# First attention of a graph network: value groups, TensorE without a loop, and the last two steps of a head's sums on GpSimd; a copy of the sweep one batch later

**Profile.** How to read it: one execution, slowest core, us unless ns; L and a number is a source line. 1 busy time by engine, 2 the same in 40 slices (tenths; PEclk the granted TensorE clock), 3 DMA queues, 4 the chain that set the end, 5 groups by cost and what they waited for, 6 DMA issues and landing times. The chain is left out here.

```text
span 1846.5 us, 54389 instructions
## 1 busy us (share of the span) xinstructions
PE 1584.3 (86%) x22195; PEld 1461.6 (79%) x22195; DVE 1386.2 (75%) x2300; ACT 1273.2 (69%) x2036; POOL 892.6 (48%) x530
## 2 busy tenths in 40 slices
PE   5699999995599994888898888866997999999995
PEld 2699999995488773877787777756997899999995
DVE  7899899981578874999999999976886454445445
ACT  1466699974455544988998889855775666666665
POOL 1889899930045544889889888923000000000000
PEclk8899999996799996999999999978998999999998
DMA  1200000000212236011101110011000000000001
GB/s 65 51 10 9 9 10 10 9 5 10 63 42 68 70 86 116 8 47 42 45 9 43 46 28 27 7 39 41 29 15 2 22 21 1 4 4 1 18 1 57
DMA packets 65094, 54.85 MB, mean 30 GB/s; under 512 B 16088, under 2 KB 58809, under 8 KB 64753
## 3 DMA queue, kind: packets, MB, share of 16 engines
q1 hardware_dynamic: 61527, 48.87, 9.9%
q0 software_dynamic: 3328, 2.56, 0.7%
HBM read 39.58 MB, written 11.83 MB: 28 GB/s over the span
## 5 line engine op out<-in xcount | busy, mean ns | idle before, releaser
L2842 PE MATMUL sage_acc<-sage_cr,sage_hl 128*128 128x448 f32 x1750 | 376.4, 370 | 11.3 <-DVE sage_hl L2958 11.3
L2842 PEld LDWEIGHTS sage_acc<-sage_cr,sage_hl 128*128 128x128 f32 x1750 | 324.3, 189 | 35.4 <-DVE sage_hl L2958 11.5
L490 POOL DMA_INDIRECT z_room<-records,e_rows x100 | 307.8, 3078 | 77.8 <-POOLq L138 39.7
L2656 PE MATMUL branch_acc<-z_room,branch_mask 128*128 128x102 bf16 (+1 forms) x5000 | 293.4, 213 | 57.9 <-DVE branch_mask L2585 42.4
L2868 ACT ACTIVATE sage_cr<-k_C 128x896 fp32r<-128x896 bf16 x250 | 235.2, 944 | 138.1 <-PE sage_acc L2842 133.3
L2591 DVE TENSOR_TENSOR branch_mask<-branch_mask,k_C 128x3126 bf16<-128x3126 bf16 x160 | 303.3, 1929 | 32.9 <-ACT branch_mask L2559 31.6
L2656 PEld LDWEIGHTS branch_acc<-z_room,branch_mask 128*128 128x128 bf16 (+1 forms) x5000 | 253.8, 100 | 80.7 <-DVE branch_mask L2585 45.7
L2928 DVE CAST sage_cr<-k_C 128x896 fp32r<-128x896 bf16 x250 | 127.8, 512 | 197.9 <-PE sage_acc L2842 197.9
L2559 ACT ACTIVATE branch_mask<-z_room 128x3126 bf16<-128x3126 f32 x80 | 225.0, 2889 | 30.3 <-PE branch_acc L2656 21.2
L2559 ACT ACTIVATE branch_mask<-branch_row,z_room 128x3126 bf16<-128x3126 f32 x80 | 225.2, 2889 | 26.0 <-PE branch_acc L2656 24.6
L2798 POOL TENSOR_TENSOR sage_xr<-sage_xr,sage_b 128x640 f32<-128x640 f32 x5 | 7.8, 1579 | 461.5 <-DMA sage_xr<-x 461.5
(11 more groups left out here) (340 smaller groups left out, 3094.1 us busy)
## 6 DMA issues: line engine op xcount, KB each, us to landing
l_v<-in_edge_attr SPq DMA_DIRECT2D x75, 96.0 KB, 1.9
z_room<-dst_row SPq DMA_DIRECT2D x12, 384.0 KB, 6.5
branch_row<-dst_row SPq DMA_DIRECT2D x12, 384.0 KB, 6.4
x<-l_x SPq DMA_DIRECT2D x10, 320.0 KB, 4.2
link<-table SPq DMA_DIRECT2D x8, 212.5 KB
z_room<-dst_row SPq DMA_DIRECT2D x4, 411.0 KB, 7.1
branch_row<-dst_row SPq DMA_DIRECT2D x4, 411.0 KB
z_room<-records,e_rows POOLq DMA_INDIRECT x100
```

What stands on the lines that cost most here:

```text
L490: pool.indirect_dma_start(slab[:, t % 2, j * ROW:(j + 1) * ROW, :].rearrange("p e f -> p (e f)"), None, k.records, bass.IndirectOffsetOnAx ...
L2656: ins = pe.matmul(block_of(e, t)[0:wide.stop - wide.start], mask[:, slot(e, s), wide], v[:, s, 0:2, :, :].rearrange("p x r c -> p (x r c)" ...
L2842: ins = pe.matmul(acc[:, bank, 0:hi - lo], hl[:, part, g % RING, :], cr[:, n % CR_SLOTS, lo - first:hi - first], start=g == 0 and part == ...
```

**Old kernel.**

- Median of 3 runs: 1853.11 us (1848.16 to 1854.4)
- Profiled execution, its own time: 1848.31 us, span 1846.5 us, mean granted clock 0.939
- PE / PEld busy: 1584.3 us (86%) / 1461.6 us (79%)
- DVE / ACT / POOL busy: 1386.2 us (75%) / 1273.2 us (69%) / 892.6 us (48%)
- Largest group of the sweep on ACT, L591: 392 instructions, 162.1 us
- Attention, L2591 DVE: 160 instructions, 303.3 us, mean 1929 ns
- Attention, L2656 PE: 5000 instructions, 293.4 us
- Attention, L2617 and L2620 DVE, seven heads each: 8.3 us and 4.8 us

**Computes.**

```python
# layer 0
neigh = segment_sum(h[edge_src] * edge_val[:, None], edge_dst, num_segments=N_NODES)
x = (1.0 + eps) * h + neigh
...
# layer 2: gat_conv, first with heads=8, out_c=16
xh = (x @ W).reshape(N, heads, out_c)
a_src = sum(xh * att_src, axis=-1)
a_dst = sum(xh * att_dst, axis=-1)
alpha = leaky_relu(a_src[src] + a_dst[dst], 0.2)
m = segment_max(alpha, dst, num_segments=N)
e = exp(alpha - m[dst])
s = segment_sum(e, dst, num_segments=N)
coef = e / s[dst]
out = segment_sum(xh[src] * coef[:, :, None], dst, num_segments=N)
```

**Patch.** In the sweep the contraction goes into batches 2, 4 and 6 of a tile instead of 1 to 6 (three larger shares), and VectorE copies its result out in batch 1 of the tile after instead of batch 0.

In the first attention GpSimd makes the values in three groups, of 7, 9 and 9 source tiles, instead of five of 5. GpSimd's and TensorE's loops over heads are written out. For all heads but the last, the multiplication of the reduced sums by the target's shares and the addition of the two halves go from VectorE to GpSimd, where they stand ahead of the next head's last value group. At source tile 0 TensorE multiplies the masks of its own three banks before it waits for the shared banks. `low` moves from a tile of its own into the room.

```diff
--- before.py
+++ after.py
@@ -93,7 +93,7 @@
 EQ = 12
 EP = (1 + 3) * FE
 DEGREES = ((0, 12, 2), (12, 18, 1), (18, 21, 1), (21, TILES, 0))
-V_PARTS = tuple((lo, lo + PERIOD) for lo in range(0, TILES, PERIOD))
+V_PARTS = ((0, 7), (7, 16), (16, TILES))
 
 
 W_AT = GROUPS * EP * EQ
@@ -449,11 +449,11 @@
 
         def contracted_in(t):
 
-            return range(1, 7) if t < TILES - 2 else range(1)
+            return (2, 4, 6) if t < TILES - 2 else (0,)
 
         def put_out(t, b):
 
-            if 1 < t < TILES - 1 and b == 0:
+            if 1 < t < TILES - 1 and b == 1:
                 return t - 2
             return t - 1 if t >= TILES - 2 and b == 3 else None
 
@@ -636,7 +636,7 @@
                 for t, b in order:
                     windows(t, b)
                     if t and b in contracted_in(t):
-                        contract(t - 1, b - contracted_in(t)[0], len(contracted_in(t)))
+                        contract(t - 1, contracted_in(t).index(b), len(contracted_in(t)))
                     if b == 3 and t + 1 < TILES:
                         turn(t + 1)
                 contract(TILES - 1, 0, 1)
@@ -2404,12 +2404,13 @@
         row = (k.roomf[:, ROOM_COLS - LIVE:ROOM_COLS], m.sb("row", [P, LIVE], F32))
         mask = m.sb("mask", [P, MASKS, LIVE], BF16)
         v_cols = TILES * 9 * w1
-        assert ATT + -(-v_cols // 2) <= SUMS_AT
+        assert ATT + -(-v_cols // 2) + TILES // PERIOD * heads <= SUMS_AT
         v = (k.roomf[:, ATT:ATT + -(-v_cols // 2)].bitcast(BF16)[:, 0:v_cols]
              .rearrange("p (t x r c) -> p t x r c", x=3, r=3, c=w1))
-        rest = m.sb("rest", [P, V_PARTS[0][1], 2, w1], F32)
+        rest = m.sb("rest", [P, max(hi - lo for lo, hi in V_PARTS), 2, w1], F32)
         tab = k.link[:, 0:TILES * w1].rearrange("p (t c) -> p t c", c=w1)
-        low = m.sb("low", [P, TILES // PERIOD, heads], F32)
+        low_at = ATT + -(-v_cols // 2)
+        low = (k.roomf[:, low_at:low_at + TILES // PERIOD * heads].rearrange("p (s h) -> p s h", h=heads))
         assert nc.sbuf_base <= k.link_at
         acc = m.ps("acc", [P, 8, BANK])
         row_in = [[m.sem(f"row_in{e}{x}") for x in range(len(CHUNKS))] for e in (0, 1)]
@@ -2513,25 +2514,38 @@
             def _(pool):
                 with on_path(pool, k, None):
                     pool.wait_ge(parts_ready, 1)
-                    with pool.Fori(0, heads) as h:
-                        link = Chain(pool, v_chain, h * (len(V_PARTS) * 6))
+                    shares = g.att[:, 2:4, :].rearrange("p x (t h) -> p t x h", h=heads)
+
+                    def values(h, n):
+                        link = Chain(pool, v_chain, (h * len(V_PARTS) + n) * 5)
+                        lo, hi = V_PARTS[n]
+                        pool.wait_ge(tiles_done, h * TILES + hi)
+                        r, of = rest[:, 0:hi - lo], v[:, lo:hi, 0:2]
+                        share = g.att[:, 0:5:4, :].rearrange("p x (t h) -> p t x h", h=heads)
+                        shape = [P, hi - lo, 2, w1]
+                        link(pool.tensor_tensor(r, tab[:, lo:hi, :].unsqueeze(2).broadcast_to(shape),
+                                                share[:, lo:hi, :, h:h + 1].broadcast_to(shape), ALU.mult))
+                        link(pool.tensor_copy(of[:, :, :, 0, :], r))
+                        link(pool.tensor_tensor(r, r, of[:, :, :, 0, :], ALU.subtract))
+                        link(pool.tensor_copy(of[:, :, :, 1, :], r))
+                        link(pool.tensor_tensor(of[:, :, :, 2, :], r, of[:, :, :, 1, :], ALU.subtract))
+                        pool.tensor_scalar(v[:, lo:hi, 2, :, :], v[:, lo:hi, 1, :, :], -1.0, None,
+                                           ALU.mult).then_inc(v_ready, 1)
+
+                    def weighed(h):
+                        both, total = room(h % 2, 0), room(h % 2, 1)
+                        pool.wait_ge(reduced, h * REDUCES + 3 * REDUCES)
+                        pool.tensor_tensor(both, both, shares[:, :, :, h:h + 1].broadcast_to([P, TILES, 2, w1]),
+                                           ALU.mult).then_inc(shared, 1)
+                        pool.wait_ge(shared, h + 2)
+                        pool.tensor_tensor(total, both[:, :, 0, :], both[:, :, 1, :], ALU.add).then_inc(added, 1)
+
+                    for h in range(heads):
                         pool.wait_ge(tab_in, h * 16 + 16)
-                        for lo, hi in V_PARTS:
-                            pool.wait_ge(tiles_done, h * TILES + hi)
-                            r, of = rest[:, 0:hi - lo], v[:, lo:hi, 0:2]
-                            share = g.att[:, 0:5:4, :].rearrange("p x (t h) -> p t x h", h=heads)
-                            shape = [P, hi - lo, 2, w1]
-                            link(pool.tensor_tensor(r, tab[:, lo:hi, :].unsqueeze(2).broadcast_to(shape),
-                                                    share[:, lo:hi, :, bass.ds(h, 1)].broadcast_to(shape), ALU.mult))
-                            for part in (0, 1):
-                                pool.nop(nofuse=True)
-                                link(pool.tensor_copy(of[:, :, :, part, :], r))
-                                link(pool.tensor_tensor(r, r, of[:, :, :, part, :], ALU.subtract))
-                            pool.nop(nofuse=True)
-                            link(pool.tensor_copy(of[:, :, :, 2, :], r))
-                            pool.nop(nofuse=True)
-                            pool.tensor_scalar(v[:, lo:hi, 2, :, :], v[:, lo:hi, 1, :, :], -1.0, None,
-                                               ALU.mult).then_inc(v_ready, 1)
+                        for n in range(len(V_PARTS)):
+                            if h and n == len(V_PARTS) - 1:
+                                weighed(h - 1)
+                            values(h, n)
 
             @block.scalar
             def _(act):
@@ -2610,7 +2624,9 @@
                         if more:
                             masked_tile(1 - e, u + e, h + 1, 1)
                         summed(e, groups[:SHARED[0]])
-                        both, total = room(e, 0), room(e, 1) if more else k.sums1[:, heads - 1]
+                        if more:
+                            return
+                        both, total = room(e, 0), k.sums1[:, heads - 1]
                         dve.wait_ge(reduced, h * REDUCES + 3 * REDUCES)
                         dve.nop(nofuse=True)
                         shares = g.att[:, 2:4, :].rearrange("p x (t h) -> p t x h", h=heads)
@@ -2631,6 +2647,22 @@
             def _(pe):
                 with on_path(pe, k, None):
                     pe.sem_inc(tiles_done, TILES)
+                    OWN = SHARED[0] * PER_BANK
+
+                    def all_of(e, s, lo, hi):
+                        for t in range(lo, hi):
+                            pe.matmul(block_of(e, t)[:, half:2 * half], k.C[:, s, t * P:(t + 1) * P],
+                                      v[:, s, 2, :, :].rearrange("p r c -> p (r c)"),
+                                      start=s == 0 and t % PER_BANK == 0, stop=False, skip_group_check=True)
+
+                    def near_of(e, s, lo, hi):
+                        for t in range(lo, hi):
+                            wide = cols(t, t + 1)
+                            ins = pe.matmul(block_of(e, t)[0:wide.stop - wide.start], mask[:, slot(e, s), wide],
+                                            v[:, s, 0:2, :, :].rearrange("p x r c -> p (x r c)"),
+                                            start=False, stop=s == LAST and t % PER_BANK == PER_BANK - 1,
+                                            skip_group_check=True)
+                        return ins
 
                     def head(e, u, h):
                         for s in range(TILES):
@@ -2639,26 +2671,21 @@
                                     pe.wait_ge(v_ready, h * len(V_PARTS) + (n + 1))
                             if s == 0:
                                 pe.wait_ge(reduced, h * REDUCES + REDUCES)
-                            for t in range(TILES):
-                                if s == 0 and t == SHARED[0] * PER_BANK:
-                                    pe.wait_ge(reduced, h * REDUCES + (REDUCES + 1))
-                                pe.matmul(block_of(e, t)[:, half:2 * half], k.C[:, s, t * P:(t + 1) * P],
-                                          v[:, s, 2, :, :].rearrange("p r c -> p (r c)"),
-                                          start=s == 0 and t % PER_BANK == 0, stop=False, skip_group_check=True)
-                            if s == 0:
+                                all_of(e, s, 0, OWN)
+                                pe.wait_ge(masked, h * MASKED + 1)
+                                near_of(e, s, 0, OWN)
+                                pe.wait_ge(reduced, h * REDUCES + (REDUCES + 1))
+                                all_of(e, s, OWN, TILES)
                                 pe.matmul(block_of(e, LAST)[:, 0:half], k.zeros[:, 0:P],
```

(17 more changed lines are left out.)

**Outcome.** New time over old: 1.0111, so slower.

The changed kernel took 1870.45 us (median of 4, 1869.18 to 1884.75) against 1853.76 us (1848.16 to 1855.11, 4 runs) before: the ratio is 1.0111, 95% interval 1.0081 to 1.014. It is slower by about 1%: 17 us by the medians, 21 us by the ratio, which is estimated from all the runs and is not the quotient of the two medians. The profiled execution's span is 1867.3 us against 1846.5.

The account below looks back on a forecast made before the run. TensorE was taken as busy nearly throughout the sweep, ScalarE and VectorE as nearly full in the attention, tied by the mask ring. The terms +17 - 10 - 3 gave +4 us: 1857 us, range 1840 to 1876.

Parts of the forecast that it names:

- largest term: Attention, change of heads: GpSimd's two steps land the sums' store about 6 us later; 2.5 us a head remain, +17 us.
- the three outcomes: Whole kernel: faster by over 0.3% chance 0.34, within 0.3% 0.27, slower by over 0.3% 0.39.
- part is absorbed: Attention: some of the store's 6 us delay is absorbed, as ScalarE waited anyway for masks VectorE now makes earlier.
- VectorE's relief of 1.9 us a head: Attention: taking L2617 and L2620 off VectorE saves it some 1.9 us a head, 13.1 us in seven.
- How GpSimd's instructions get their time: Attention sums: 3.5 us waiting, 2.1 work, 1.8 waiting, 1.1 work; work scaled from 0.48 us for 170 elements.
- 10 us for TensorE without a loop: Attention: without its loop TensorE loses the stall at every second head, about 3.3 us three times, -10 us.
- 3 us from a later copy: Sweep: VectorE's later copy gives back about 3 us of TensorE's 4.3 us wait for VectorE's one-hots.
- larger value groups: Attention: fewer, larger value groups roughly keep GpSimd's elements and their cost to VectorE.

Follow-up runs that it names:

- with GpSimd's load and no late room: Changed kernel, GpSimd weighing and adding, but the sums between heads lie in the finished head's row buffer, not a slot of the mask ring: 1846.31 us, ratio 0.9972.

**Why the prediction was right in its largest term and short in its sum.**

I forecast 1857 us, +4 us, with 1840 to 1876 as the range. Measured were 1870.45 us. Slower was the likeliest of the three outcomes (0.39), but not by much. The range held, but it was wide (36 us) against a move of 17. Its largest term was right, and a gain in the sum did not exist.

**The main cause of the measured outcome: the last two steps of a head's sums take longer on GpSimd, and a slot of the ring of masks is waited for behind them.** The prediction said so and put the store about 6 us later at a price of 2.5 us a head, 17 us in seven. Measured: from the end of the reduction to ScalarE's next use of the slot 10.4 us on the mean of seven changes of heads, where the kernel before shows 4.4 and 5.0 at the two at which the slot was waited for; 47.6 us of ScalarE's waits for the store in seven heads, 1.1 before. With the two steps back on VectorE alone the kernel took 1850.3 us instead of 1870.4, and a head 63.6 us instead of 66.1: 2.5 us a head, 18 in seven. With GpSimd still doing them, but the sums lying in another buffer than the ring's slot, it took 1846.3 us. That last run changes neither the work nor the engine, only what waits behind it, and shows that without the wait there is no loss.

**The size: right, and in part by luck.** Against the kernel in which VectorE weighs, the slot comes free 5.4 us later (10.4 against 5.0) and a head is 2.5 us longer. With VectorE weighing and only the store put off, by three extra copies, it comes 7.2 us later and a head is 4.6 us longer. With the two steps moved and nothing else of the change, it comes 13.9 us after the reduction, some 9.2 later than at the two changes of heads that the kernel before shows, and a head is 6.2 us longer. In all three, 2.7 to 3.0 us of the delay are absorbed and the rest reaches the end of the head in full. One change of heads shows where: ScalarE waits 7.89 us for the store, and VectorE, which still has work, waits 5.39 us for ScalarE. The prediction said that part is absorbed but worked out no number for it, so that its 2.5 us came out so closely is luck.

VectorE's relief of 1.9 us a head does not show in these sizes. With VectorE weighing and GpSimd doing a like multiplication and addition on scratch data, a head was 2.1 us longer though the slot came free only 1.4 us later. So GpSimd's load costs VectorE about what the relief gives; that is an estimate from these runs: none has the relief alone, and the load brought its own 1.4 us of lateness with it.

**How GpSimd's instructions get their time: nearly as forecast.** I expected 3.5 us of waiting for VectorE's instruction, 2.1 us of work, then 1.8 of waiting and 1.1 of work, 8.5 us; the multiplication lasted 4.83 us, some 3.3 of them waiting, and the addition 2.40, 7.2 us. The 2.1 and 1.1 us do not follow from 0.48 us for 170 elements, which in proportion give 2.4 and 1.2; with VectorE idle, which happened where the two steps were moved and nothing else, they took 1.67 and 0.96. The Trainium skill, "SBUF — State Buffer", section "SBUF: two separate sides", says that the port pair shared by VectorE and GpSimd is an exclusive lock, held for the whole instruction by whichever started first; a VectorE instruction takes part if it has two inputs in SBUF, against a GpSimd instruction that reads SBUF, or runs in a two-port mode. The traces agree in both directions: GpSimd's multiplication of 4.83 us outlasted VectorE's instruction of 3.47, and where GpSimd started 0.12 us ahead, VectorE's multiplication took 2.21 us instead of 1.04. For the work itself, the Trainium skill's "GPSIMD Engine Reference", section "Elementwise — side-by-side cycle accounting", gives about 2.6 cycles an element, at the 1.2 GHz that it states an estimated 1.8 us for 850. The trace has 1.6 us from the end of VectorE's instruction, at 987.2, to 988.8, and 1.67 us with VectorE idle.

**The step that failed: 10 us for TensorE without a loop.** I took ScalarE's wait of 6.18 us at a change of heads with the loop's jump, against 2.88 us at one without, for a cost of the jump, and three such for a gain of 10 us. The trace of the kernel before speaks against it in two ways. First, three of its five long waits are not the jump's: ScalarE waited 5.67, 6.18 and 7.04 us at the three changes of heads with a jump, but at those without one 2.86, 2.88, 7.08 and 7.09. At the last three changes TensorE stood for 4.1 us until GpSimd's first value group was done, jump or not. This is one without a jump:

```profile
1036.37 1.26 PE L2645 MATMUL branch_acc<-z_room,k_C 128*128 128x51 bf16 x25 [4.07 <-POOL z_room L2533]
...
1040.11 5.69 ACT L2559 ACTIVATE branch_mask<-branch_row,z_room 128x3126 bf16<-128x3126 f32 x2 [7.08 <-PE branch_acc L2656]
```

Second, the jump costs no time in the length of a head: the three distances between heads across a jump were 61.5, 62.1 and 63.3 us, mean 62.3, and the four without one had a mean of 62.8. The stalls did go with the change: of 34.0 us of idle time ahead of the weight loads, put down to issue, 15.3 were ahead of the first head, where 15.0 are still there; the other 19, at five changes of heads, are gone. But the time did not follow. All of the attention's changes except the two moved steps, together with the sweep's, gave 1850.3 us, no less than before (ratio 0.9996, 0.9978 to 1.0015), and about 5 us more than the sweep's part alone, with intervals that overlap. In place of -10 us there was no gain. One engine's idle time at two places is no price; the length of a head is. Without the 10 us the sum would have been +14 us, 1867.

**The sweep: right.** I forecast 3 us from a later copy; alone it gave 5 us (ratio 0.9974, 0.9949 to 0.9999), which does not differ from 3 by what the runs resolve. VectorE's wait ahead of the copies fell from 37.6 to 7.5 us, and its wait for TensorE's products rose from 0.6 to 18.7, so most of the wait had cost nothing, as TensorE was busy nearly all the while.

**What the larger value groups do.** I had them as neutral, at roughly the same elements for GpSimd; with one instruction less a group it has 5525 a head instead of 6375. Together with the written-out loops they brought no gain in time, but without them GpSimd was still busy with a group when the sums came and reached them 6.7 to 12.1 us late: the two steps moved alone made the kernel 40 us slower, twice what they cost in the change.

**What stays open.** The attention's other parts look a few us slower than nothing: 1850.3 us with them and the sweep's part, 1845.5 with the sweep's part alone. The intervals overlap, and no run parts the groups, the written-out loops, TensorE's order at source tile 0 and the new place of `low`.

**What to carry to other kernels.**

Before moving work from a full engine to an idle one, follow its output: if a buffer of a ring is freed behind it, the latency of the move counts, and not the busy time that it takes away. Here 1.9 us of relief a head were bought with 5.4 us of latency, of which 2.5 reached the end; with the buffer elsewhere the same move cost nothing. And read the price of a stall from the distance between repetitions with and without it, not from the wait of one engine, and look at every repetition before giving the stall a cause.

**What the runs showed of the hardware.**

- Two instructions on GpSimd, of 850 and 425 float32 elements, took 1.67 and 0.96 us with VectorE idle and 4.83 and 2.40 us beside VectorE's stream. The cost also goes the other way: with GpSimd's load and no late room VectorE's mean for the masks was 2108 ns against 1875 ns without that load, 35 us in 160 instructions, while its idle time ahead of them fell from 43.3 to 18.7 us. Part of what looks like slower instructions had been waiting before.
- GpSimd's gathers in the sweep, unchanged, fell from 3134 to 1965 ns on the mean with the change (2206 ns with the sweep's part alone). The median did not move (1049 and 1050 ns): only one gather in four did, once a tile. Before and after:

```profile
191.59 10.04 POOL L490 DMA_INDIRECT z_room<-records,e_rows  x1 [0.30 <-issue]
```

```profile
166.35 4.23 POOL L490 DMA_INDIRECT z_room<-records,e_rows  x1 [5.80 <-PE swp_pT L608]
```

The gather of 10.04 us became one of 4.23 us behind a wait of 5.80 us for TensorE, the same 10.0 us in all. So busy time here became waiting, and no work went away. What holds the gather itself for 10 or 4 us, no run shows.
